# The second feed-forward matmul on plain fp32 operands, without the high/low split of its inputs

## The edit

The Silu outputs are written once, as plain fp32, and `fc2` is kept as plain fp32, written directly by the dequantisation. The second matmul makes one fp32 matmul for each group of hidden units in place of three fp32r ones. The second Silu activation, the subtractions on VectorE and GpSimd, and the split of `fc2` go, with their semaphores; a tensor `setup_tail` keeps the room that the setup uses.

```diff
-        fc2 = sb("fc2", [128, 2, 8, D], F32R)
+        fc2 = sb("fc2", [128, 8, D])
-        at = sb("at", [128, 2, 8, CH], F32R)
-        full = sb("full", [128, 2, CH])
+        at = sb("at", [128, 8, CH])
+        setup_tail = sb("setup_tail", [128, 8 * CH])
 # TensorE, down
-                        if t == 0 and k < 2:
-                            pe.wait_ge(s.at_lo_first, 2 * c + k + 1)
-                        elif t % 3 == 0:
-                            pe.wait_ge(s.at_lo, 14 * c + 8 * (t // 3) + k - 1)
-                        for ap, wq in PARTS:
-                            o = mm(bk[0:T, down_bank(t), (t % 2) * D:(t % 2 + 1) * D],
-                                   at[:, ap, k, (t % 3) * T:(t % 3 + 1) * T], fc2[:, wq, k, :],
-                                   start=(k == 0 and (ap, wq) == PARTS[0]), stop=(k == 7 and (ap, wq) == PARTS[-1]))
+                        if t % 3 == 0:
+                            pe.wait_ge(s.f1_done, 16 * c + 8 * (t // 3) + k + 1)
+                        o = mm(bk[0:T, down_bank(t), (t % 2) * D:(t % 2 + 1) * D],
+                               at[:, k, (t % 3) * T:(t % 3 + 1) * T], fc2[:, k, :],
+                               start=(k == 0), stop=(k == 7))
 # ScalarE
-            act.wait_ge(s.fc2_raw, 1)
-            A(fc2[:, 0].rearrange("p a n -> p (a n)"), scale, ACT.Copy).then_inc(s.fc2_split, 1)
...
-                    if u in (2, 3):
-                        act.wait_ge(s.at_lo_first, 2 * c + u - 1)
-                    else:
-                        act.wait_ge(s.at_lo, 14 * c + max(u - 3, 0))
-                    A(full[:, u % 2, :], bank, ACT.Silu, bias=fb1[:, u % 8:u % 8 + 1])
-                    A(at[:, 0, u % 8, :], bank, ACT.Silu, bias=fb1[:, u % 8:u % 8 + 1]).then_inc(s.f1_done, 1)
+                    A(at[:, u % 8, :], bank, ACT.Silu, bias=fb1[:, u % 8:u % 8 + 1]).then_inc(s.f1_done, 1)
 # VectorE: at_low(c), groups 0 and 1, is gone
-                    v.tensor_tensor(at[:, 1, u, :], full[:, u, :], at[:, 0, u, :].bitcast(F32), ALU.subtract
-                                    ).then_inc(s.at_lo_first, 1)
 # GpSimd: at_low(c, 2, 8), at_low(c, 8, 13) and at_low(c, 13, 16) are gone, and the split of fc2
-                    g.tensor_tensor(at[:, 1, u % 8, :], full[:, u % 2, :], at[:, 0, u % 8, :].bitcast(F32),
-                                    ALU.subtract).then_inc(s.at_lo, 1)
...
-            g.tensor_tensor(fc2[:, 1].rearrange("p a n -> p (a n)"), scale,
-                            fc2[:, 0].rearrange("p a n -> p (a n)").bitcast(F32), ALU.subtract
-                            ).then_inc(s.fc2_split, 1)
```

More of the change, by code:

```diff
@@ L106, in __init__ @@
         self.fc2_raw = sem("fc2_raw")
-        self.fc2_split = sem("fc2_split")
         self.gbias_done = sem("gbias_done")
@@ L161, in __init__ @@
         self.f1_done = sem("f1_done")
-        self.at_lo_first = sem("at_lo_first")
-        self.at_lo = sem("at_lo")
         self.f2_ready = sem("f2_ready")
@@ L530, in down @@
                     if t == 0:
-                        pe.wait_ge(s.fc2_split, 2)
+                        pe.wait_ge(s.fc2_raw, 1)
                         pe.wait_ge(s.f1_done, 16 * c + 5)
                     for k in range(8):
-                        if t == 0 and k < 2:
-                            pe.wait_ge(s.at_lo_first, 2 * c + k + 1)
-                        elif t % 3 == 0:
-                            pe.wait_ge(s.at_lo, 14 * c + 8 * (t // 3) + k - 1)
-                        for ap, wq in PARTS:
-                            o = mm(bk[0:T, down_bank(t), (t % 2) * D:(t % 2 + 1) * D],
-                                   at[:, ap, k, (t % 3) * T:(t % 3 + 1) * T], fc2[:, wq, k, :],
-                                   start=(k == 0 and (ap, wq) == PARTS[0]), stop=(k == 7 and (ap, wq) == PARTS[-1]))
+                        if t % 3 == 0:
[3 more added lines that the diff above has]
+                               start=(k == 0), stop=(k == 7))
                     if t % 2:
@@ L789, in silu @@
                     if u == 0:
-                        act.wait_ge(s.fc2_split, 2)
+                        act.wait_ge(s.fc2_raw, 1)
                     act.wait_ge(s.f1_ready, 16 * c + u + 1)
-                    if u in (2, 3):
-                        act.wait_ge(s.at_lo_first, 2 * c + u - 1)
-                    else:
-                        act.wait_ge(s.at_lo, 14 * c + max(u - 3, 0))
-                    A(full[:, u % 2, :], bank, ACT.Silu, bias=fb1[:, u % 8:u % 8 + 1])
-                    A(at[:, 0, u % 8, :], bank, ACT.Silu, bias=fb1[:, u % 8:u % 8 + 1]).then_inc(s.f1_done, 1)
+                    A(at[:, u % 8, :], bank, ACT.Silu, bias=fb1[:, u % 8:u % 8 + 1]).then_inc(s.f1_done, 1)
             def residue(c, t):
@@ L1021, in apply1 @@
                                     ALU.subtract, ALU.mult).then_inc(s.ln1_done, 1)
-            def at_low(c):
-                for u in range(2):
-                    dve.wait_ge(s.f1_done, 16 * c + u + 1)
-                    v.tensor_tensor(at[:, 1, u, :], full[:, u, :], at[:, 0, u, :].bitcast(F32), ALU.subtract
-                                    ).then_inc(s.at_lo_first, 1)
             def xt_low(i):
@@ L1146, in step @@
                     norm1(i)
-                if back:
-                    at_low(c)
                 if front:
@@ L1197, in _ @@
             dve.wait_ge(s.loads_q2, 32)
-            v.scalar_tensor_tensor(out=scale, in0=quant, scalar=-128.0, in1=scale, op0=ALU.add, op1=ALU.mult
-                                   ).then_inc(s.fc2_raw, 1)
+            v.scalar_tensor_tensor(out=fc2[:].rearrange("p a n -> p (a n)"), in0=quant, scalar=-128.0, in1=scale,
+                                   op0=ALU.add, op1=ALU.mult).then_inc(s.fc2_raw, 1)
             residual(0)
@@ L1227, in far_product @@
                                     ALU.mult).then_inc(s.far_done, 1)
-            def at_low(c, lo, hi):
-                for u in range(lo, hi):
-                    pool.wait_ge(s.f1_done, 16 * c + u + 1)
-                    g.tensor_tensor(at[:, 1, u % 8, :], full[:, u % 2, :], at[:, 0, u % 8, :].bitcast(F32),
-                                    ALU.subtract).then_inc(s.at_lo, 1)
             def step(i, front, back):
@@ L1245, in step @@
                                         ).then_inc(s.rs1_done, 1)
-                if back:
-                    at_low(c, 2, 8)
                 if front:
@@ L1261, in step @@
                     far_product(i, 0)
-                if back:
-                    at_low(c, 8, 13)
                 if front:
@@ L1268, in step @@
                                     ).then_inc(s.near_done, 1)
-                if back:
-                    at_low(c, 13, 16)
                 if front:
@@ L1279, in _ @@
             g.tensor_tensor(fc1[:, 1], fc1_raw, fc1[:, 0].bitcast(F32), ALU.subtract).then_inc(s.fc1_split, 1)
-            pool.wait_ge(s.fc2_split, 1)
-            g.tensor_tensor(fc2[:, 1].rearrange("p a n -> p (a n)"), scale,
-                            fc2[:, 0].rearrange("p a n -> p (a n)").bitcast(F32), ALU.subtract
-                            ).then_inc(s.fc2_split, 1)
             step(1, True, True)
```

## What the kernel has to compute

```python
z  = layernorm(h2)
a  = silu(z @ fc1 + b1)              # 708 x 1024
y  = a @ fc2 + b2                    # 708 x 256
# fc1, fc2 = (q - 128) * scales, all in fp32
```

## Baseline

| | before |
|---|---|
| time, median of 3 | 888.69 us (887.8 to 892.85) |
| span of the profiled execution | 890.2 us |
| TensorE matmul, busy | 747.5 us (84%) |
| VectorE busy | 666.1 us (75%) |
| GpSimd busy | 402.8 us (45%) |
| ScalarE busy | 305.6 us (34%) |
| chain that ended last | issue 36%, POOL 21%, DVE 17%, PE 15%, ACT 1% |

### One profiled run, no edit

How to read it: one execution, slowest core, us unless ns; L and a number is a source line. 1 busy time by engine, 2 the same in 40 slices (tenths; PEclk the granted TensorE clock), 3 DMA queues, 4 the chain that set the end, 5 groups by cost and what they waited for, 6 DMA issues and landing times.

```text
span 890.2 us, 12344 instructions
## 1 busy us (share of the span) xinstructions
PE 747.5 (84%) x4400; PEld 691.5 (78%) x4400; DVE 666.1 (75%) x1007; ACT 305.6 (34%) x584; POOL 402.8 (45%) x225
## 2 busy tenths in 40 slices
PE   7787637897799959897789869897789779897788
PEld 5766536896689958896689859896689769896688
DVE  7979696669777796779687795779677886779620
ACT  1225101653036400743046400743046401732053
POOL 0201353349423781359334761369234861469043
PEclk9879768899899988998899988998899989998889
DMA  9400021001000000001000000001000100000001
GB/s 242 138 2 1 1 80 54 1 1 39 11 19 1 21 19 22 6 0 38 11 17 0 30 8 27 1 0 38 11 17 0 36 5 19 0 11 0 11 12 33
DMA packets 10049, 21.80 MB, mean 24 GB/s; under 512 B 855, under 2 KB 6851, under 8 KB 9386
## 3 DMA queue, kind: packets, MB, share of 16 engines
q1 hardware_dynamic: 9660, 20.22, 7.4%
q10 hardware_dynamic: 366, 1.27, 0.5%
HBM read 15.66 MB, written 5.80 MB: 24 GB/s over the span
## 4 chain that ended last, share of the span: by engine, by line
issue 36%; POOL 21%; DVE 17%; PE 15%; ACT 1%; POOLq 0%; DVEq 0%; ACTq 0%
POOL at L1232 7%; POOL uc L1226 4%; PE banks L522 4%; PE banks L455 3%; POOL h L1274 3%; PE banks L540 3%; DVE ln L1020 3%; DVE ln L1088 2%; POOL rs L1240 2%; DVE uc L1056 2%; POOL res L1259 2%; DVE xf L1099 2%; DVE xf L1103 2%; PE banks L483 2%; POOL rs L1244 1%
## 5 line engine op out<-in xcount | busy, mean ns | idle before, releaser
L483 PE MATMUL banks<-idft,xf 118*128 118x236 f32 x384 | 119.5, 489 | 95.0 <-DVE xf L1103 95.0
L1232 POOL TENSOR_TENSOR at<-full,at 128x354 fp32r<-128x354 f32 x112 | 156.6, 1416 | 88.1 <-ACT at L798 87.4
L483 PEld LDWEIGHTS banks<-idft,xf 118*128 118x128 f32 x384 | 101.4, 269 | 111.1 <-DVE xf L1103 83.8
L540 PE MATMUL banks<-fc,at 128*118 128x256 f32 x1152 | 147.4, 284 | 2.7 <-POOL at L1232 2.7
L540 PEld LDWEIGHTS banks<-fc,at 128*118 128x118 f32 x1152 | 140.0, 180 | 5.3 <-POOL at L1232 4.7
L522 PE MATMUL banks<-zt,fc 128*128 128x354 f32 x768 | 143.1, 345 | 0.6 <-DVE zt L1041 0.6
L522 PEld LDWEIGHTS banks<-zt,fc 128*128 128x128 f32 x768 | 135.1, 204 | 0.9 <-DVE zt L1041 0.9
L797 ACT ACTIVATE full<-banks,small 128x354 f32<-128x354 f32 x128 | 71.5, 558 | 154.9 <-POOL at L1232 103.9
L455 PE MATMUL banks<-xt,win 128*128 128x356 f32 x576 | 98.9, 329 | 0.8 <-issue 0.7
L455 PEld LDWEIGHTS banks<-xt,win 128*128 128x128 f32 x576 | 96.4, 192 | 2.2 <-issue 2.1
L1226 POOL TENSOR_TENSOR uc<-vf,kf 118x512 f32<-118x512 f32 x32 | 72.3, 2282 | 52.2 <-ACT vf L681 52.1
(11 more groups left out here) (126 smaller groups left out, 1089.2 us busy)
## 6 DMA issues: line engine op xcount, KB each, us to landing
out<-res SPq DMA_DIRECT2D x21, 236.0 KB
xp<-in_x SPq DMA_DIRECT2D x8, 588.0 KB, 4.2
setup<-in_fc_q SPq DMA_DIRECT2D x2, 1024.0 KB, 6.2
setup<-in_fc_scales SPq DMA_DIRECT2D x2, 1024.0 KB, 8.9
proj<-in_proj SPq DMA_DIRECT2D x2, 635.2 KB, 14.9
ids<-in_ids SPq DMA_DIRECT2D x8, 128.0 KB, 6.9
w<-in_w SPq DMA_DIRECT2D x1, 768.0 KB, 11.1
vf<-in_win SPq DMA_DIRECT2D x1, 768.0 KB, 17.3
```

Of the source, the lines that this page charges most:

```text
L483: o = mm(bk[:, q, k * BL:(k + 1) * BL], xf[j][:, f % 2, q, k * 128:(k + 1) * 128], idft[:, f, :], start=(f == 0 and k == 0), stop=(f == 3) ...
L540: o = mm(bk[0:T, down_bank(t), (t % 2) * D:(t % 2 + 1) * D], at[:, ap, k, (t % 3) * T:(t % 3 + 1) * T], fc2[:, wq, k, :], start=(k == 0 an ...
L1232: g.tensor_tensor(at[:, 1, u % 8, :], full[:, u % 2, :], at[:, 0, u % 8, :].bitcast(F32), ALU.subtract).then_inc(s.at_lo, 1)
```

## Expected

VectorE was taken to bound the spectral products, TensorE the stretches from last taps to first spectrum and at step end. Seven steps -37 us, last step +3.3, setup -1: sum -35 us, 854 us; range 841 to 871 us.

## Measured

Change in run time: -5.6%.

The kernel with the change takes 839.73 us (median of 4 runs, 838.88 to 840.98) against 888.81 us before: a ratio of 0.9441 with a 95% interval of 0.9419 to 0.9464, 49 us faster. The profiled execution of after took 840.98 us, with a span of 839.2 us.

What follows compares the result with a forecast made beforehand.

Steps and rivals of the forecast that it cites:

- the normalisation: VectorE's normalisation in a middle step: four tiles take 3.22 us beside GpSimd's subtractions, 0.74 us for two; -1.5 us a step.
- The setup: Before the steps: the setup loses a copy and a subtraction, -1 us.
- The products: VectorE's spectral products in a middle step: about nine operations lose roughly 0.65 us each beside GpSimd's subtractions; -5.5 us without them.
- The step that failed: The sum for a middle step: +1.7 us TensorE, -5.5 us products, -1.5 us normalisation, giving -5.3 us.
- the last step: The last step has no VectorE products and six second-matmul tiles on the path: +3.3 us.
- TensorE's added work: Second matmul in fp32: 0.55 us more per tile, three of six tiles on the path, +1.7 us a middle step.
- The strongest way to the other side: VectorE's slowness comes from remaining GpSimd work and moves to other operations; only TensorE terms left, +15 us, 904 us.
- ScalarE: The halved Silu work on ScalarE follows VectorE's gain and adds none.

Runs made afterwards that it cites:

- two edits: In the kernel after, GpSimd subtractions put back each step: six in the first half, 840.57 us; eight beside the spectral products, 852.79 us.

## Afterwards

### Why the prediction was wrong in size and right in direction

Predicted were 854 us, with 841 to 871 us as the range; measured were 839.7 us against 888.8 us before.

**The main cause.** The kernel became faster mainly because fourteen GpSimd subtractions a step no longer hold up VectorE. With them put back alone into the kernel after, where nothing waits for their results, the median rose from 839.7 to 878.9 us (to 882.0 us in the mean of ten runs): 39 of the 49 us. In a late step they bring back 1.5 + 2.5 + 1.4 = 5.4 us of waits for VectorE, and with them a lower granted clock (mean 0.922 against 0.937). The other 10 us were not isolated; the setup shows 4 us of them in the trace (below). The rest may be the waits of Silu for the subtractions, the two subtractions on VectorE, and the heavier operands of the real ones. They do act on the same stretches: in the kernel before with the fp32 form alone, where all split work stays, these stretches are 7.2 to 7.5 us a step longer than after, not 5.4 us. That the fp32 form itself is not the cause is shown from both sides: alone in the kernel before it left the time as it was (889.0 us), and with the split work gone and three fp32r matmuls kept the kernel took 813.7 us.

**How the two engines meet.** A VectorE product of 1024 elements took 1.86 us beside GpSimd's subtractions and 1.23 us without them, and four tiles of the normalisation 3.22 us against 1.38 us. The Trainium skill (SBUF — State Buffer, "Who interferes with whom") says that a VectorE instruction with two inputs in SBUF contends with a GpSimd instruction that reads SBUF, and ("SBUF: two separate sides") that whoever starts first has the shared ports for its whole instruction. The first of these covers the products, which have two such inputs; the normalisation's operation reads one tensor and two scalars a row, and that it is slowed is what the trace shows. The setup of the kernel before agrees. There a VectorE operation with two inputs, on six elements a row, took 2.43 us and ended with GpSimd's subtraction, where in after it took 0.17 us:

```profile
147.34 4.63 POOL L1281 TENSOR_TENSOR fc<-setup,fc 128x2048 fp32r<-128x2048 f32 x1 [19.64 <-ACT fc L783]
...
149.56 2.43 DVE L973 TENSOR_TENSOR mv<-st 118x6 f32<-118x6 f32 x1
```

**The products.** VectorE's products of the spectra were to gain 5.5 us a step (the prediction's nine operations at 0.65 us make 5.85 us). The two stretches that hold them, from the first spectrum to the second inverse transform, lost 3.05 + 1.87 = 4.9 us, although they also hold 0.2 to 0.4 us of added TensorE work. Estimating the undisturbed time from a shorter operation of the same kind worked: 1.25 us expected, 1.23 us measured.

**The step that failed.** The prediction added up a step from TensorE's added matmul time (+1.7 us), the products (-5.5 us) and the normalisation (-1.5 us): -5.3 us. TensorE's clock had no term in this sum, so work that does not change was put at no change. A late step lost 6.86 us, and the stretch from the first matmul of step 1 to that of the last step lost 50 us, not 37 us. The clock accounts for all of the 1.56 us a step that are missing: the stretch behind the normalisation, the second part of the first matmul, lost 1.29 us that was not forecast at all, and the gate matmuls behind it 0.28 us. Before, TensorE idled between the transposes while VectorE was held up, and the next twelve passes ran at 0.57 of full clock; after, at 1.00. The other two misses cancel: the normalisation was worth 2.10 us and not 1.5 us (its own rows, 3.22 - 2 x 0.74, make 1.74 us), and the products 0.6 us less than forecast. That the clock takes part is shown by the granted clock of these stretches; why it falls in just this place stays open. With all fourteen subtractions put back it fell there in five of seven steps, and with six of them put back in two of seven, after waits of the same length (about 1.2 and 0.5 us).

**The setup.** A copy and a subtraction that go were put at -1 us; measured were -4.07 us up to the first step's matmul. The subtraction held VectorE's chain of tiny operations for 2.43 us, and the TensorE work behind that wait ran slower, by some 1.6 us between the transposes' start and the first matmul (6.45 us against 4.82 us). From the patch matmul to the first matmul group step 1 took 14.3 us in both kernels that split `fc2` and 10.4 us in the seven that do not.

**TensorE's added work.** Forecast were 0.55 us a tile and +1.7 us a step on the path. Measured were +1.05 us around tiles 0 and 1 and +0.61 us at tile 5, as forecast; the last step took 3.05 us more, forecast +3.3 us. Put alone into the kernel before, the fp32 form changed nothing (888.98 against 890.63 us); without the split work it costs 26 us (839.7 against 813.7 us). Most of the difference is the clock again, not the matmuls. In the stretches that TensorE's own work sets, the form costs about 18 us in the kernel after (2.1 us a step and 3 to 3.5 us in the last). But the second inverse transform of a late step became 1.36 us shorter when the form went into the kernel before, and 1.29 us longer when it went into the kernel without split work.

**The strongest way to the other side** was that GpSimd's remaining work would only move its collisions. They did move. The bias add on the rows, which before met a product of 1024 elements (first two lines, 4.29 us), now meets one of 768 elements (last two, after):

```profile
623.24 4.45 POOL L1274 TENSOR_TENSOR h<-h,biases 118x1536 f32<-118x1536 f32 x1
624.48 4.29 DVE L1099 TENSOR_TENSOR xf<-xf,uc 118x1024 f32<-118x1024 f32 x1
...
578.99 4.94 POOL L1239 TENSOR_TENSOR h<-h,biases 118x1536 f32<-118x1536 f32 x1
...
580.68 4.07 DVE L1081 TENSOR_TENSOR xf<-xf,ln 118x768 f32<-118x768 f32 x1
```

But in this step the large GpSimd operations that stay beside the products collide as before (4.07 us here, 4.29 us there), so the eight subtractions that went took their losses with them.

**ScalarE** was put at nothing, and the second Silu put back alone cost nothing (838.9 us).

### What to carry to other kernels

Before work is moved to GpSimd because that engine is idle, look at what VectorE does in the same microseconds and compare one VectorE operation there with the same one elsewhere in the trace; here 14 small subtractions a step, for which nothing waited, cost 39 us when they were put back into a kernel of 840 us. Where TensorE waits and works in turns, compare stretches only where the granted clock is the same, and give the range a term for its fall moving to another place: two edits that cost 1 and 13 us alone cost 39 us together. A plain fp32 matmul in place of three fp32r ones is no gain on TensorE (3.62 against 3.01 us a tile); it pays through the split work that it makes needless. With neither the split work nor the fp32 form the kernel took 813.7 us, though without the low parts in its sum.

### What the runs showed of the hardware that was not expected

- The granted clock moves gains from one place to another. The same 24 passes of the second inverse transform took 8.15 us in a late step of after, 6.73 us with six subtractions put back, and 5.05 us in every second step with eight put back (granted clock 0.60 and 1.00 at the ends of that range). With VectorE held up elsewhere in the step this time came back; why is not shown.
- One program can settle in more than one pattern: with all fourteen subtractions its runs lay at 878 us (mean granted clock 0.922 to 0.928) or at 888 us (0.915 to 0.917). Within the profiled execution the period went from 95.96 us in steps 2 and 3 to 99.0 us in steps 5 and 6.
- A VectorE operation on 6 elements a row took 2.43 us instead of 0.17 us beside one large GpSimd subtraction.
